# A fused attention, expert and recurrent-cell kernel: the cell's tanh results in PSUM, its update as three instructions, its last product ahead of the identity products, and new orders of work

**Profile.** One profiled execution on the slowest core, in us unless ns is written; L12 is line 12 of the kernel. 1 busy time (PEld: TensorE's weight loads), 2 busy tenths in 40 slices (PEclk: granted clock), 3 DMA queues, 4 the chain that ended last, 5 costly groups with the idle time before them and its releaser, 6 DMA issues. The chain is left out here.

```text
span 937.7 us, 37787 instructions
## 1 busy us (share of the span) xinstructions
PE 875.4 (93%) x13299; PEld 760.9 (81%) x13299; DVE 865.1 (92%) x2860; ACT 810.3 (86%) x2617; POOL 624.4 (67%) x1100
## 2 busy tenths in 40 slices
PE   6799999999999999999999999999999999999876
PEld 3588888888888888888888888888888888897652
DVE  3789999999999999999999999999999999999836
ACT  4798999999989998999899999998999899887754
POOL 5667777667766776676667666766676667656510
PEclk9899999999999999999999999999999999999988
DMA  6840000000000000000000000000000000000006
GB/s 131 229 103 2 2 2 3 3 2 3 3 3 3 2 3 3 3 2 3 3 3 3 2 3 3 3 2 3 3 3 2 3 3 3 3 2 2 3 2 179
DMA packets 37992, 17.35 MB, mean 19 GB/s; under 512 B 9176, under 2 KB 37792, under 8 KB 37808
## 3 DMA queue, kind: packets, MB, share of 16 engines
q1 hardware_dynamic: 37248, 14.67, 6.2%
q0 software_dynamic: 128, 0.07, 0.1%
q10 hardware_dynamic: 432, 0.21, 0.1%
HBM read 10.74 MB, written 4.19 MB: 16 GB/s over the span
## 5 line engine op out<-in xcount | busy, mean ns | idle before, releaser
L349 PE MATMUL ps<-cst,Ex 128*128 128x128 f32 x1024 | 163.7, 279 | 26.3 <-DVE Ex L857 25.9
L843 DVE TENSOR_REDUCE mx<-ps 128x8 f32<-128x512 f32 (+1 forms) x292 | 171.7, 611 | 11.1 <-PE ps L334 11.1
L1122 POOL TENSOR_TENSOR h<-Ex 128x512 f32<-128x512 f32 (+1 forms) x146 | 166.1, 1138 | 14.2 <-POOL h L1126 12.6
L970 DVE SCALAR_TENSOR_TENSOR acc<-ps,we,acc 128x128 f32<-128x128 f32 x448 | 155.5, 347 | 13.3
L649 ACT ACTIVATE Ex<-Ex 128x512 f32<-128x512 f32 (+1 forms) x292 | 167.4, 583 | 0.0
L660 ACT ACTIVATE ET<-ps 128x512 f32<-128x512 f32 (+1 forms) x292 | 150.8, 543 | 18.9 <-PE ps L349 18.3
L857 DVE TENSOR_TENSOR Ex<-ps,mx 128x512 f32<-128x512 f32 (+1 forms) x292 | 166.5, 609 | 0.0
L349 PEld LDWEIGHTS ps<-cst,Ex 128*128 128x128 f32 x1024 | 115.5, 142 | 38.7 <-DVE Ex L857 37.3
L418 PEld LDWEIGHTS ps<-xT,w 128*128 128x128 f32 x1024 | 123.9, 191 | 25.0 <-issue 24.8
L701 ACT ACTIVATE hT<-ps,col 128x128 f32<-128x128 f32 x512 | 139.2, 392 | 3.3 <-PE ps L418 2.9
L418 PE MATMUL ps<-xT,w 128*128 128x128 f32 x1024 | 141.1, 282 | 0.0
(11 more groups left out here) (113 smaller groups left out, 1983.4 us busy)
## 6 DMA issues: line engine op xcount, KB each, us to landing
out_dram<-x SPq DMA_DIRECT2D x15, 256.0 KB, 2.7
x<-in_x_dram SPq DMA_DIRECT2D x7, 512.0 KB, 7.2
cx<-in_ctx_dram SPq DMA_DIRECT2D x7, 512.0 KB, 7.5
w<-in_L_ffn_W_dram SPq DMA_DIRECT2D x2, 512.0 KB, 5.4
x<-in_x_dram SPq DMA_DIRECT2D x1, 256.0 KB, 3.2
cx<-in_ctx_dram SPq DMA_DIRECT2D x1, 256.0 KB, 3.5
out_dram<-x SPq DMA_DIRECT2D x2, 128.0 KB, 3.0
b<-in_L_ffn_b_dram SPq DMA_DIRECT2D x9, 4.0 KB
```

The lines of the kernel that those rows point to most:

```text
L349: m = e.transpose(b[:, 128 * n:128 * n + 128], Ex[:, j % 2, r, 128 * n:128 * n + 128], ident)
L843: e.tensor_reduce(mx[:, j % 2, r, 4 * lo:4 * hi], b[:, 256 * lo:256 * hi].rearrange("p (j k) -> p j k", k=64), AX.X, ALU.max).then_inc(sig ...
L970: m = e.scalar_tensor_tensor(x[:, t, :] if n == 8 else d, b[:, 128 * k:128 * k + 128], we[:, t % 2, n - 1:n], d, ALU.mult, ALU.add)
L1122: e.tensor_tensor(u, v[:, :, :, 0:32], v[:, :, :, 32:64], ALU.add).then_inc(sig("half1"), 1)
```

**Timings so far.**

| | before |
|---|---|
| time, median of 3 | 938.55 us (938.53 to 939.06) |
| the profiled execution | 939.48 us, span 937.7 us |
| TensorE matmul busy | 875.4 us (93%) |
| TensorE weight load busy | 760.9 us (81%) |
| VectorE busy | 865.1 us (92%) |
| ScalarE busy | 810.3 us (86%) |
| GpSimd busy | 624.4 us (67%) |
| from 500 to 600 us: TensorE, VectorE, ScalarE, GpSimd busy | 96.67, 97.22, 91.34, 69.35 us |
| from 900 to 920 us, the same | 15.00, 5.80, 6.75, 0.74 us |

**Reference program.**

```python
x = x + _L0_xattn_ref(_layernorm(x), ctx, ctx, ...)   # 16 heads of 8, blocks of 64 rows, softmax
x = x + _L0_ffn_ref(_layernorm(x), ...)               # 8 experts, top 2 by a gate, relu
x = x + _L1_xattn_ref(_layernorm(x), ctx, ctx, ...)   # 16 heads of 8, no biases
x = x + _L1_ffn_ref(_layernorm(x), ...)               # a recurrent cell

def _L1_ffn_ref(x, wf, uf, bf, wi, ui, bi, wc, uc, bc, wo, uo, bo, in_c):
    def step(c, xt):                                  # 128 steps of 64 rows, one after the other
        ft = jax.nn.sigmoid(xt @ wf.T + c @ uf.T + bf)
        it = jax.nn.sigmoid(xt @ wi.T + c @ ui.T + bi)
        gt = jnp.tanh(xt @ wc.T + c @ uc.T + bc)
        return ft * c + it * gt, None
    c_final, _ = lax.scan(step, c0, x)
    return jnp.tanh(jnp.einsum('tbi,oi->tbo', x, wo) + c_final @ uo.T + bo)
```

**Modification.** The two sigmoid gates' tanh (TG) are written to the free quarter of the cell's PSUM bank, in one buffer in place of two in SBUF. The update's one instruction on 128 columns becomes two on 64, so that the update has three. The cell's next input product waits for the update in place of the tanh. The offsets and lags are smaller in places, the loop is two iterations shorter, and the order of the helpers is another on all four engines, with the banks (`USES`) that follow from it. Behind the loop the product with `uo` comes ahead of the identity products, of which one in place of two is issued before the sum that all wait for. In the diff, of the lags and banks only the beginning is shown.

```diff
-EARLY = 2
...
-L1, L2, L3 = 5, 9, 14
-LAG = {"h0": 3, "kv": 2, "sA": 2, "pv": 5, "q": 2, "e3": 4, "turnw": 3, "e1": 4, "turnx": 1, "wx": 3,
...
+L1, L2, L3 = 5, 8, 13
+LAG = {"pv": 5, "yb": 3, "y0": 3, "turnw": 2, "turnx": 1, "e0": 4, "wx": 2, "y1": 3, "e2": 4, "q": 2,
...
-FIRST, LAST = 0, NT + 17
+FIRST, LAST = 0, NT + 15
...
-        TG = sb("TG", [P, 2, 128])
         CG = sb("CG", [P, 3, 128])
-        AB = sb("AB", [P, 2, 128])
+        ig = sb("ig", [P, 2, 64])
         cU = sb("cU", [P, 128])
 
         banks = [ctx.enter_context(nc.psum_tensor(f"ps{i}", [P, 512], F32)) for i in range(8)]
         lstm = banks[7]
+        TG = lstm[:, 384:512]
 
...
                 if t == 0:
                     e.wait_ge(sig("wT"), 4)
                 else:
-                    e.wait_ge(sig("gates"), 2 * t)
+                    e.wait_ge(sig("C"), 2 * t + 1)
                 for n, w in enumerate((WF, WI, WC)):
...
-                hidden(i, 0)
-                keys_values(i)
-                step(i, 0)
                 values(i)
-                query(i)
-                turn_e(i, 3)
-                turn_w(i)
-                turn_e(i, 1)
-                turn_x(i)
-                out_inputs(i)
-                project(i)
                 expert_bias(i)
                 experts(i, 0)
+                turn_w(i)
+                turn_x(i)
+                turn_e(i, 0)
+                out_inputs(i)
+                experts(i, 1)
                 turn_e(i, 2)
-                turn_r(i)
+                query(i)
                 gate(i)
                 ctx_turn(i)
-                experts(i, 1)
-                turn_e(i, 0)
+                project(i)
+                hidden(i, 0)
+                turn_e(i, 3)
+                turn_e(i, 1)
                 step(i, 1)
                 scores(i)
                 hidden(i, 1)
                 cell_inputs(i)
+                turn_r(i)
+                keys_values(i)
+                step(i, 0)
 
             mine, lo = [], 0
             for adder, n in TAIL:
@@ -530,22 +529,21 @@
                 return e.matmul(banks[k % 7][:, 0:128 * n], ident, src, start=(part == 0), stop=(part == 1),
                                 skip_group_check=True)
 
-            for _, reader, _, chain, step, first in USES:
-                e.wait_ge(sig(reader), step * (SPAN[chain][1] - 1) + first)
-            for k in range(EARLY):
-                share(k, 0)
             e.wait_ge(sig("C"), 2 * NT + 1)
             c_end = CG[:, (2 * NT) % 3, 0:64]
             e.matmul(lstm[0:64, 384:512], c_end, wT[:, UO, :], start=True, stop=True, skip_group_check=True)
             e.matmul(lstm[64:128, 384:512], c_end, wT[:, UO, :], start=True, stop=True,
                      skip_group_check=True).then_inc(sig("uo"), 1)
+            for _, reader, _, chain, step, first in USES:
+                e.wait_ge(sig(reader), step * (SPAN[chain][1] - 1) + first)
+            share(0, 0)
             e.wait_ge(sig("cU"), 1)
             for k in range(len(mine)):
-                if k >= EARLY:
-                    if k >= 7:
-                        e.wait_ge(sig("tanh"), [n for n, (adder, _) in enumerate(TAIL) if adder == "pe"][k - 7] + 1)
-                    share(k, 0)
                 share(k, 1).then_inc(sig("pre_pe"), 1)
+                if k >= 6:
+                    e.wait_ge(sig("tanh"), [n for n, (adder, _) in enumerate(TAIL) if adder == "pe"][k - 6] + 1)
+                if k + 1 < len(mine):
+                    share(k + 1, 0)
...
                 k, o = 2 * t + half_step, 64 * half_step
                 e.wait_ge(sig("z"), k + 1)
-                if k >= 2:
-                    e.wait_ge(sig("AB"), k - 1)
-                e.activation(TG[:, k % 2, 0:64], lstm[:, o:o + 64], ACT.Tanh, bias=col[:, BF + 4:BF + 5])
-                e.activation(TG[:, k % 2, 64:128], lstm[:, 128 + o:192 + o], ACT.Tanh, bias=col[:, BF + 5:BF + 6])
+                e.wait_ge(sig("C"), k + 1)
+                e.activation(TG[:, 0:64], lstm[:, o:o + 64], ACT.Tanh, bias=col[:, BF + 4:BF + 5])
+                e.activation(TG[:, 64:128], lstm[:, 128 + o:192 + o], ACT.Tanh, bias=col[:, BF + 5:BF + 6])
                 e.activation(CG[:, k % 3, 64:128], lstm[:, 256 + o:320 + o], ACT.Tanh,
                              bias=col[:, BC:BC + 1]).then_inc(sig("gates"), 1)
 
...
+                scale(i)
+                gates(i, 0)
+                keys_values(i)
+                turn_w(i)
+                turn_x(i)
                 turn_e(i, 0)
-                scale(i)
-                relus(i, 1)
+                out_inputs(i)
+                exps(i, 1)
+                turn_e(i, 2)
+                query(i)
+                ctx_turn(i)
+                exps(i, 0)
                 relus(i, 0)
-                keys_values(i)
-                gates(i, 0)
-                query(i)
-                turn_w(i)
+                widen(i)
+                gates(i, 1)
                 turn_e(i, 3)
                 turn_e(i, 1)
-                widen(i)
-                exps(i, 0)
-                turn_x(i)
-                out_inputs(i)
-                turn_e(i, 2)
+                exps(i, 2)
+                relus(i, 1)
+                exps(i, 3)
                 turn_r(i)
-                exps(i, 3)
-                ctx_turn(i)
-                exps(i, 1)
-                gates(i, 1)
-                exps(i, 2)
...
-                    e.wait_ge(sig("half2"), 2 * (j - 2) + 1 + r // 2)
+                    e.wait_ge(sig("half2"), 2 * (j - 2) + 2 - r // 2)
...
                 e.wait_ge(sig("gates"), k + 1)
                 e.wait_ge(sig("C"), k + 1)
-                e.scalar_tensor_tensor(AB[:, k % 2, :], TG[:, k % 2, :], 1.0, CG[:, k % 3, :],
+                e.scalar_tensor_tensor(TG[:, 0:64], TG[:, 0:64], 1.0, CG[:, k % 3, 0:64], ALU.add, ALU.mult)
+                e.scalar_tensor_tensor(ig[:, k % 2, :], TG[:, 64:128], 1.0, CG[:, k % 3, 64:128],
                                        ALU.add, ALU.mult).then_inc(sig("AB"), 1)
                 e.wait_ge(sig("AB"), k + 1)
-                e.scalar_tensor_tensor(CG[:, (k + 1) % 3, 0:64], AB[:, k % 2, 0:64], 0.5, AB[:, k % 2, 64:128],
+                e.scalar_tensor_tensor(CG[:, (k + 1) % 3, 0:64], TG[:, 0:64], 0.5, ig[:, k % 2, :],
                                        ALU.mult, ALU.add).then_inc(sig("C"), 1)
...
+                differences(i, 2)
+                maxima(i, 3)
+                differences(i, 3)
+                combine(i, 0)
+                normal(i)
+                combine(i, 1)
+                combine(i, 2)
+                stats_inputs(i)
+                combine(i, 3)
+                update(i, 0)
+                combine(i, 4)
+                combine(i, 5)
+                combine(i, 6)
                 combine(i, 7)
+                gate(i)
                 combine(i, 8)
+                gate_top(i)
+                sums(i)
+                gate_index(i)
+                project(i)
+                gate_float(i)
+                inverse(i)
+                stats_attention(i)
+                stats_experts(i)
+                gate_weights(i)
+                spread(i)
+                update(i, 1)
                 maxima(i, 0)
-                update(i, 1)
                 maxima(i, 1)
                 differences(i, 0)
+                maxima(i, 2)
                 differences(i, 1)
-                maxima(i, 2)
-                maxima(i, 3)
-                differences(i, 2)
-                differences(i, 3)
-                sums(i)
-                normal(i)
-                inverse(i)
-                gate_float(i)
-                stats_inputs(i)
-                stats_experts(i)
-                gate_weights(i)
-                update(i, 0)
-                project(i)
-                stats_attention(i)
-                combine(i, 0)
-                spread(i)
-                combine(i, 1)
-                combine(i, 2)
-                gate(i)
-                combine(i, 3)
-                gate_top(i)
-                combine(i, 4)
-                combine(i, 5)
-                gate_index(i)
-                combine(i, 6)
...
-                if 2 * j + g:
-                    e.wait_ge(sig("half2"), 2 * j + g)
+                if 2 * j + 1 - g:
+                    e.wait_ge(sig("half2"), 2 * j + 1 - g)
...
+                gate_pieces(i)
+                halves(i, 1)
+                halves(i, 0)
                 spread_values(i)
-                gate_pieces(i)
-                halves(i, 0)
-                halves(i, 1)
+                keys(i, 0)
                 keys(i, 1)
-                keys(i, 0)
+                spread(i)
+                add_bias(i)
                 gate_sum(i)
-                add_bias(i)
-                spread(i)
```

More of the change, by code:

```diff
@@ L31 @@
 BQ, BK, BV, B1, BF, BI, BC, CI = 0, 1, 2, 3, 11, 12, 13, 14
-L1, L2, L3 = 5, 9, 14
-LAG = {"h0": 3, "kv": 2, "sA": 2, "pv": 5, "q": 2, "e3": 4, "turnw": 3, "e1": 4, "turnx": 1, "wx": 3,
```

(8 more changed lines are left out.)

**Predicted.** VectorE, busy 97 of 100 us, was taken to bound the repeating part, with TensorE next. Gains of 22 (periods) + 2 (end) + 3 (fewer iterations) - 3 (input product's wait) = 24 us gave 914 us, range 901 to 928 us.

**Effect.** The kernel now needs 4.1% less time.

| | before | after |
|---|---|---|
| time, median | 938.8 us (938.53 to 940.3) | 900.84 us (900.06 to 901.45) |
| ratio, 95% interval | | 0.9592 (0.9575 to 0.9609) |
| span of the profiled execution | 937.7 us | 898.3 us |
| busy: TensorE, VectorE, ScalarE, GpSimd | 875.4, 865.1, 810.3, 624.4 us | 855.6, 809.9, 805.3, 622.3 us |
| period of the repeating part | 13.44 us | 12.63 us |

The account below looks back on a forecast made before the run.

Parts of the forecast that it names:

- That TensorE waits for VectorE's differences, and that the update is slow by contention: Repeating part: TensorE's lost 6.9 us in 15 periods all go to VectorE's differences; over half the update's cost is SBUF contention.
- The size of the update: VectorE's update in each step: three instructions at 250 ns, 750 in all against 1096 ns, freeing 0.7 us a period.
- the cap on what TensorE could give back: Repeating part: TensorE becomes the bound, at most its 0.46 us of idle time a period comes back, 0.37 us counted.
- The count of periods: Repeating part: 0.37 us a period was counted over 60 periods, 22 us in all.
- The new orders remove no work, and I give them nothing: Order of the helpers: no work is removed by the new orders, so they were given no gain.
- The drain and the ramp: One iteration less of second attention and cell gives 3 us; the input product behind the update in the drain costs 3 us.
- The end: Drain: moving the final product ahead of identity products gains about 3 us, 2 us after identity products run later at low clock.
- The strongest way to the other side: One tanh buffer and the input product behind the update make TensorE wait 0.45 us more in 60 periods, about 960 us; slower 0.08.

**Why the prediction was wrong in size and right in its cause.**

**The main cause of the measured outcome** is that the update of the cell's state stopped losing time beside GpSimd, so that VectorE has its differences ready and no wait of TensorE for VectorE is left in the repeating part. The update fell from 1096 to 665 ns a step, the period from 13.44 to 12.63 us, and 47 full periods at 0.80 us are 37.7 of the 39.4 us between the spans. With the new update put into the kernel before and only the cell's input product moved (behind the next tile's first hidden products), the kernel took 898.27 us (0.9564 of the time before), against 900.84 us (0.9592) with the whole change. With the whole change but the tanh left in SBUF it took 943.08 us, no better than before. The moved product with the old update was not tried; the rows say that it takes 0.670 us a period in either place, and that what vanished is the wait for the differences.

**That TensorE waits for VectorE's differences, and that the update is slow by contention: right.** The timeline before shows it in one period. One update stands beside small work of GpSimd, the other beside its large additions:

```profile
503.50 0.28 DVE L981 SCALAR_TENSOR_TENSOR AB<-TG,CG 128x128 f32<-128x128 f32 x1
...
503.66 0.20 POOL L1147 TENSOR_TENSOR we<-wa,wb 128x8 f32<-128x8 f32 x1 [1.86 <-DVE wb L949]
503.81 0.23 DVE L984 SCALAR_TENSOR_TENSOR CG<-AB 128x64 f32<-128x64 f32 x1
...
508.74 1.27 POOL L1122 TENSOR_TENSOR h<-Ex 128x512 f32<-128x512 f32 x1
...
509.23 0.93 DVE L981 SCALAR_TENSOR_TENSOR AB<-TG,CG 128x128 f32<-128x128 f32 x1
...
510.16 0.73 POOL L1126 TENSOR_TENSOR h<-h 128x256 f32<-128x256 f32 x1
510.20 0.77 DVE L984 SCALAR_TENSOR_TENSOR CG<-AB 128x64 f32<-128x64 f32 x1
```

The slow instruction ends when GpSimd's does, within 0.2 us. This holds throughout: of the 128 first instructions (L981) 56 take over 450 ns, and each of them ends 0.145 to 0.153 us behind an instruction of GpSimd; of the second (L984) 57 do, each 0.08 us behind one. So the update does not run at half speed, it stands until GpSimd is through. With the tanh in PSUM it runs beside the same kind of addition in its shortest time:

```profile
500.93 0.74 POOL L1124 TENSOR_TENSOR h<-h 128x256 f32<-128x256 f32 x1
...
501.10 0.22 DVE L978 SCALAR_TENSOR_TENSOR ps<-ps,CG 128x64 f32<-128x64 f32 x1
501.23 0.21 DVE L979 SCALAR_TENSOR_TENSOR ig<-ps,CG 128x64 f32<-128x64 f32 x1
501.48 0.23 DVE L982 SCALAR_TENSOR_TENSOR CG<-ps,ig 128x64 f32<-128x64 f32 x1
```

Of its first instruction 57 of the 128 start during such an addition, and the range over all of them is narrow (minimum, median and maximum in ns, first and last start):

```profile
L978 DVE SCALAR_TENSOR_TENSOR ps<-ps,CG x128: 218/231/233, 134.7 to 876.2; 128x64 f32<-128x64 f32 x128
```

The Trainium skill, page "SBUF — State Buffer", section "Who interferes with whom", says that a VectorE instruction with two SBUF inputs contends with a GpSimd instruction that reads SBUF, and one with at most one SBUF input, outside the two-port modes, does not. These traces agree where GpSimd adds 256 or 512 columns: 0.93 us beside such an addition and 0.28 us elsewhere for the same instruction, and never over 233 ns with one input in PSUM. Beside GpSimd's power on 4 columns, which reads SBUF too and lasts 1.02 us, the instruction with two SBUF inputs took 0.30 us (in the kernel with the new orders and the old update), so that here not every such read costs something that can be seen.

**The size of the update: nearly right.** I put three instructions at 250 ns each, 750 in all; they take 227, 214 and 224 ns, 665 in all, and 0.86 us a period came free where I had 0.7.

**The step that failed is the cap on what TensorE could give back.** I took its idle time beside the differences, 0.46 us a period, for all that it lost, and counted 0.37 us of it. The loss was 0.80 us and more. Matmuls overlap: in a row of products each is shown as 0.28 us long (with its end modelled), but the next starts 0.11 us behind it. Idle time of the products is only seen behind the shown end of the last one, so a stall that took 0.64 us from start to start was shown as 0.48 us of idle time. A second, short stall among the next transposes, 0.16 us, was shown as none. The rows of the weight loads (PEld) in the same trace had nearly the whole loss (from 500 to 700 us):

```profile
L349 PEld LDWEIGHTS ps<-cst,Ex 128*128 128x128 f32 x240 | 26.7, 141 | 9.6 <-DVE Ex L857 9.5
...
L428 PEld LDWEIGHTS ps<-identb,wep 128*72 128x72 bf16 x15 | 1.6, 109 | 2.7 <-DVE Ex L857 2.7
```

That is 9.5 + 2.7 us in 15 periods, 0.81 us in each. When the same products ran with no wait (the run at 898.27 us), the period was 12.57 us, so 13.44 - 12.57 = 0.87 us a period came back, nearly all of it in these two places. The floor that I had assumed, 13.43 - 0.46 = 12.97 us, was no floor. The Trainium skill, page "TensorE: Matmul & The Clock Gate", section "Step-by-step: what each phase is for", says that the drain of one matmul overlaps the fill of the next; the trace agrees, with starts 0.11 us apart for products shown as 0.28 us long.

**The count of periods was too high, which hid part of the error.** I took 60, from a repeating part between about 60 and 860 us; but the period is 13.44 us only from about 140 to 771 us, which is 47 periods, and below 11.9 us in the tiles ahead of that. 60 x 0.37 = 22 us was forecast, and 47 periods with 0.80 us less in each gave 37.7 us. With the right count the forecast term would have been 17 us, so that the time came this near to my range by luck.

**"The new orders remove no work, and I give them nothing": wrong for the orders alone, right in the sum.** With the old update kept, the new orders took 919.56 us against 939.92 us, and the old update took 804 ns a step in its new places in place of 1096. But once the update no longer contends there is nothing left for them to save: the old orders with one moved product do as well (898.27 us). The two halves of the change are two remedies for one loss, and their gains do not add.

**The drain and the ramp: the sum about right, one term not.** I counted 3 us gained by fewer iterations and 3 us lost by the input product's wait, 0 in all. The wait was about right: the idle time ahead of the input products that the cell's chain ends rose from 5.7 to 8.3 us. The gain was not: the drain became 6.1 us shorter with that wait in it, but the ramp 7.0 us longer, a loss of 0.9 us in the sum. **The end:** I gave the reordered end 2 us. The span from the last update to the end did fall by 2.6 us, but with the old end put back the kernel took 900.46 us, so that edit is worth nothing that the times can show. In the traces it is worth about 1 us (22.8 us from the last update to the end with the old end, 21.7 us with the new one). The identity products run at the lower clock with either end (0.53 and 0.55 granted from 870 to 880 us), and behind the last state's product a tanh waits 2.09 us for them.

**The strongest way to the other side did not come.** It was a wait of the input product for the update, 0.45 us in each of 60 periods, with 960 us (27 us more would be 966 us). Such a wait exists: with the new update alone and the product at its old place the kernel took 928.13 us (13.08 us a period in place of 12.57), 30 us more than with the product behind the next tile's first hidden products. The whole change avoids it in the full part, as its update comes early enough; in the drain it is there (1.56 us of idle time ahead of one input product).

What stays open: the new orders need 0.06 us more a period than the old ones with the moved product (12.63 against 12.57 us). No wait for VectorE is shown in either; from start to start four groups of TensorE's products take 0.03 to 0.05 us more a period, and the query products 0.10 us less. Which neighbours do this was not tried.

**What to carry to other kernels.**

Read what a wait costs a pipelined engine from start to start of its instructions, against the same instructions where they run without a wait, and not from the idle time that the products' rows show; here 0.46 us shown were 0.87 us lost, while the rows of the weight loads showed 0.81 us. An instruction of VectorE whose mean is twice its best time is a candidate for another place of one operand: look at its slow and its fast instances beside GpSimd, and put one input into PSUM if TensorE or ScalarE makes it anyway. A new dependence can be made free by moving the one helper that has to wait, and where it goes decides 19 to 30 us; a whole new order was not needed.

**What the runs showed of the hardware that I had not expected.**

The place of a product among its neighbours has a price. The same six input products, with no wait in either case, took 0.865 us a period (start to start) between products with 64 columns of weights (128*64 in the rows, 128 rows by 64 columns), and 0.670 us between full ones (128*128); keys and step beside them took 0.10 and 0.05 us more. In the timeline of the first of these two runs (the new update, the product behind keys and values, in front of the step):

```profile
510.01 0.66 PE L289 MATMUL ps<-wT,cx 128*64 128x128 f32 x8
510.60 0.94 PE L473 MATMUL ps<-xT,wT 128*128 128x128 f32 x6
511.46 0.57 PE L486 MATMUL ps<-CG,wT 128*64 128x64 f32 x12
```

That is 0.35 us a period, and 917.73 against 898.27 us in all: one helper moved by one line is worth 19 us (0.9773 and 0.9564 of the time before). The Trainium skill, page "TensorEngine Tiling (Array Packing)", section "Key Properties", says that a change of the tiling mode drains TensorE; these runs fit it, with two more changes between 64 and 128 columns in the slower one; that a drain is what the time goes into is not shown.
